# Message normalisation of a two-layer GNN kernel: moved from ScalarE to VectorE

### What does this kernel compute?

```python
ei, ej = (e[0], e[1])
x = jnp.concatenate((h[ei], h[ej], d2), axis=-1)
msg = jax.nn.silu(x @ mW1 + mb1)
msg = _layer_norm(msg, ln_g, ln_b)          # (msg - mu) * rsqrt(var + eps) * g + b
msg = jax.nn.silu(msg @ mW2 + mb2)
agg = jax.ops.segment_sum(msg, ei, num_segments=h.shape[0])
y = jnp.concatenate((h, agg), axis=-1)
y = jax.nn.silu(y @ uW1 + ub1) @ uW2 + ub2
x1 = layernorm(x + h + y)                   # h is x
# second layer: mean over neighbours of x1, a linear layer with relu, residual, layernorm
```

### Which lines change?

The four per-tile ACT instructions (scale and bias, 128x256 each) go, with the `shift` instruction that made their bias and its semaphore. DVE does the same arithmetic, (row - mean) * inverse root, in four in-place instructions after the last Newton step, ahead of `pre` of the next quad. PE waits on the same semaphore as before, now raised by DVE.

```diff
@@ ACT
-            def norm(q, par):
-                ac.wait_ge(s["shift"], q + 1)
-                for u in range(QT):
-                    last = nc.scalar.activation(act[:, par, u, :], act[:, par, u, :], ACT.Identity,
-                                                bias=shift[:, par, u:u + 1], scale=nwt[:, par, 3, u:u + 1])
-                last.then_inc(s["norm"], 1)
-
...
                 if live(q - 1, QUADS):
                     message(q - 1, 1 - par)
-                if live(q, QUADS):
-                    norm(q, par)
@@ DVE, end of norm
                 dve.wait_ge(s["newt"], (q + 1) * NEWTON_OPS)
-                if later(q, 2):
-                    dve.wait_ge(s["norm"], q - 1)
-                nc.vector.scalar_tensor_tensor(out=shift[:, par, :], in0=m[:, 4], scalar=-1.0, in1=nwt[:, par, 3],
-                                               op0=ALU.mult, op1=ALU.mult).then_inc(s["shift"], 1)
+                for u in range(QT):
+                    last = nc.vector.tensor_scalar(act[:, par, u, :], act[:, par, u, :], m[:, 4, u:u + 1],
+                                                   nwt[:, par, 3, u:u + 1], ALU.subtract, ALU.mult)
+                last.then_inc(s["norm"], 1)
```

More of the change, by code:

```diff
@@ L217, in gnn @@
         nwt = sb("nwt", [P, 2, 4, QT])
-        shift = sb("shift", [P, 2, QT])
         tnum_i = sb("tnum_i", [P, CHUNKS], i32)
@@ L288, in gnn @@
         EDGE = [["staged", "gat0", "gat1", "loc0", "loc1", "wgt0", "wgt1", "hott", "qexp", "pre", "silu", "bst", "mom", "newt",
-                 "shift", "norm", "ztr", "zev", "mm", "msg", "add0", "add1", "oh", "rank", "sel", "base", "prod", "posf", "sidx"],
+                 "norm", "ztr", "zev", "mm", "msg", "add0", "add1", "oh", "rank", "sel", "base", "prod", "posf", "sidx"],
                 ["hot", "agg", "acc"]]
```

### Where does the old version spend its time?

One profiled execution on the slowest core, in us unless ns is written; L12 is line 12 of the kernel. 1 busy time (PEld: TensorE's weight loads), 2 busy tenths in 40 slices (PEclk: granted clock), 3 DMA queues, 4 the chain that ended last, 5 costly groups with the idle time before them and its releaser, 6 DMA issues.

```text
span 5003.7 us, 78162 instructions
## 1 busy us (share of the span) xinstructions
PE 3701.3 (74%) x15597; PEld 2734.1 (55%) x15598; DVE 2915.6 (58%) x11562; ACT 1379.0 (28%) x2573; POOL 2583.9 (52%) x2725
## 2 busy tenths in 40 slices
PE   6877777777777777777777777677894777777775
PEld 3455555555555566666666666455583444444444
DVE  5655555555555666666666666466555555545555
ACT  0244444444444444444444444100030000000003
POOL 0066556565565555555555555100004777777753
PEclk9987777777777889999889999899997888888888
DMA  2333222332332444444444444666403333333323
GB/s 54 103 93 93 90 92 91 92 94 90 91 92 92 124 133 138 137 138 136 137 136 139 137 139 135 160 190 185 143 1 114 105 105 105 105 104 105 105 77 104
DMA packets 281644, 563.52 MB, mean 113 GB/s; under 512 B 57407, under 2 KB 128659, under 8 KB 281583
## 3 DMA queue, kind: packets, MB, share of 16 engines
q0 software_dynamic: 124416, 343.51, 22.6%
q1 hardware_dynamic: 150772, 212.91, 15.0%
q10 hardware_dynamic: 6395, 6.40, 0.6%
HBM read 423.51 MB, written 139.08 MB: 112 GB/s over the span
## 4 chain that ended last, share of the span: by engine, by line
PE 62%; DMA 10%; ACT 10%; issue 9%; DVE 4%; DVEq 2%; POOL 1%; SPq 1%; ACTq 1%; POOLq 0%
PE ps L774 16%; PE ps L762 10%; ACT arena L955 8%; PE ps L881 8%; PE ps L802 8%; PE ps L749 8%; DMA arena<-x_tab,esrc 7%; PE ps L884 2%; PE ps L775 2%; PE ps L711 2%; PE ps L832 2%; DMA arena<-msg_tab 1%; PE ps L738 1%; POOL arena L604 1%; DMA arena<-x_tab 1%
## 5 line engine op out<-in xcount | busy, mean ns | idle before, releaser
L582 POOL DMA_INDIRECT msg_tab<-arena,sidx x880 | 865.3, 983 | 892.8 <-ACT arena L973 662.0
L572 POOL DMA_INDIRECT arena<-p_tab,idx x880 | 864.3, 982 | 556.6 <-DVE idx L1328 288.4
L604 POOL DMA_INDIRECT arena<-x_tab,esrc x832 | 789.2, 949 | 299.1 <-issue 142.9
L749 PE MATMUL ps<-ident,arena 128*128 128x128 f32 x1760 | 388.3, 393 | 727.7 <-ACT arena L955 727.7
L881 PE MATMUL ps<-arena 128*125 x1760 | 661.3, 464 | 337.8 <-DMA arena<-x_tab,esrc 296.1
L774 PE MATMUL ps<-w,arena 128*128 128x256 f32 x3520 | 894.7, 387 | 0.9 <-ACT arena L964 0.9
L1356 DVE BATCH_NORM_STATS2 bst<-arena 128x6 f32<-128x256 f32 x880 | 331.2, 418 | 879.2 <-ACT arena L949 879.1
L749 PEld LDWEIGHTS ps<-ident,arena 128*128 128x128 f32 x1760 | 308.5, 204 | 813.2 <-ACT arena L955 613.7
L802 PE MATMUL ps<-arena 128*125 128x256 f32 x2180 | 640.6, 430 | 122.2 <-DVE arena L1461 92.7
L881 PEld LDWEIGHTS ps<-arena 128*125 128x125 f32 x1760 | 378.9, 225 | 603.3 <-issue 516.9
L774 PEld LDWEIGHTS ps<-w,arena 128*128 128x128 f32 x3520 | 608.4, 193 | 125.0 <-ACT arena L964 1.3
(11 more groups left out here) (199 smaller groups left out, 4248.0 us busy)
## 6 DMA issues: line engine op xcount, KB each, us to landing
arena<-msg_tab SPq DMA_DIRECT2D x545, 264.0 KB
arena<-loc_tab SPq DMA_DIRECT2D x220, 125.0 KB
arena<-p_tab,idx POOLq DMA_INDIRECT x880
msg_tab<-arena,sidx POOLq DMA_INDIRECT x880
arena<-x_tab,esrc POOLq DMA_INDIRECT x832, 2.8
arena<-x_tab SPq DMA_DIRECT2D x50, 128.0 KB, 2.0
arena<-in_x_dram SPq DMA_DIRECT2D x50, 112.0 KB
p_tab<-arena SPq DMA_DIRECT2D x50, 112.0 KB
```

The costliest lines, as they stand in the source:

```text
L572: pool.indirect_dma_start(out=gat[:, par, u, 0:D], out_offset=None, in_=p_tab[:, :], in_offset=bass.IndirectOffsetOnAxis(ap=idx[:, par, u: ...
L582: pool.indirect_dma_start(out=msg_tab[part][:, :], in_=msg[:, par, u, :], in_offset=None, out_offset=bass.IndirectOffsetOnAxis(ap=sidx[:, ...
L604: pool.indirect_dma_start(out=ring[:, tile % RING, 0:D], out_offset=None, in_=x1_tab[:, :], in_offset=bass.IndirectOffsetOnAxis(ap=esrc[:, ...
L749: last = nc.tensor.transpose(ps[:, PZ + h, u * P:(u + 1) * P], act[:, par, u, h * P:(h + 1) * P], ident[:, :])
```

### How long did it take before?

| | |
|---|---|
| time, median of 3 runs | 5003.13 us (5003.01 to 5013.02) |
| profiled execution: time, and its span | 5005.49 us, 5003.7 us |
| first and last L955 (first stage) | 246.1 us, 3168.0 us |
| busy in the span: PE, DVE, ACT, POOL | 74%, 58%, 28%, 52% |
| 300 to 1600 us, 100 quads without visits: busy PE, DVE, ACT, POOL | 952.1, 714.5, 556.4, 779.9 us; granted clock 0.79 |
| 2100 to 3000 us, 66 quads with visits: busy PE, DVE, ACT, POOL | 690.0, 608.0, 371.1, 521.3 us; granted clock 0.91 |
| one indirect DMA on POOL (L582 / L572), idle between two in a row | 983 / 982 ns, 0.30 us |
| L955, four a quad | 589 ns each |
| chain of waits, 700 to 728 us | PE 76%, ACT L955 14.8% |
| PE from the start of the transposes to its last matmul (chain of waits): quad from 712.27 us; quads from 2009.03 and 2022.84 us (2 and 3 visits) | 10.07 us; 10.29 and 11.08 us |
| L762, expansion of a quad, from 714.03 us; from 2012.22 us | 3.62 us; 1.89 us |

### What happened to the run time?

Run time went down by 8.1%.

The kernel after takes 4598.22 us (median of 4 runs, 4593.76 to 4608.68), the kernel before 5003.07 us. The ratio is 0.919, 95% interval 0.9169 to 0.921. The prediction was 4580 us with a range of 4460 to 4700 us.

A forecast was written before the change was run, and what follows sets the result against it. PE, waiting for ACT's normalisation, was taken to bound the first stage; afterwards PE, DVE and POOL lie near 10 to 11 us a quad. Gains of 246 us without visits and 177 us with them sum to 423 us: 4580 us, range 4460 to 4700.

The forecast's parts named there:

- this wait and this order: First stage: PE stands 3.48 us a quad before its transposes because ACT's normalisation is ordered behind the message silu.
- The cost on DVE: Four added DVE normalisation instructions, from 0.334 us each of a like operation, about 1.4 us a quad, not behind the message.
- The new bound without visits: First-stage quads without visits: DVE's loop some 9.4 us, POOL 10.2; quad falls from 13.0 to 10.8 us, 246 us in all.
- The quads with visits: First-stage quads: about 11 us with two visits, only 0.8 us gained with three; average 13.64 becomes 12.0, 177 us.
- The sum: First-stage gains with and without visits together: 423 us, giving 4580 us.
- The other side: DVE's normalisation holds back POOL's indirect DMAs or following addition and silus: 0.3 us more a quad, about 5070 us; slower 0.02.
- PE's clock: PE's expansion in quads without visits: a shorter pause may bring the higher clock, but PE then no longer bounds.

### Why was the prediction right, and which of its terms were not?

**The cause of the gain.** The normalisation stood behind the previous quad's message silu in ACT's order, that silu waits for PE's multiplications, and PE waits for the normalisation: every quad had a piece in which PE waited for ACT because ACT had waited for PE. Before, PE lost 347.9 us in 100 quads on it. The proof is the kernel before with nothing but ACT's order changed, the normalisation ahead of the message silu and still on ACT: 4606.61 us against 5003 us, ratio 0.9186 (0.9158 to 0.9214), with the whole change at 0.919. Neither less work on ACT nor DVE's shorter instructions are needed for a gain of this size. But the two equal ratios are in part chance. The kernel after lost some 70 us by the place in which the code of its longer DVE loop came to lie, as told below. With that code moved it took 4527.58 us, 79 us less than the kernel with only ACT's order changed, which has no such loss; so the move to DVE is worth something on top of the order. The prediction named this wait and this order, and that part held.

**The cost on DVE.** The prediction took 1.4 us for four instructions, from 0.334 us each of a like operation later in the kernel. Measured were 1.42 us in the quad read at 715.58 us, in front of the next addition as forecast, and on average 1.47 us a quad (155.5 us for 424 instructions, 300 to 1400 us). The cost hides in the quads without visits, since DVE there waits for gathered rows (114.7 us in 106 quads).

**The new bound without visits, mis-sized.** The prediction had DVE's loop at 9.4 us and POOL's issue of indirect DMAs at 10.2 us and took 10.8 us a quad, above both, without a row for the difference. Measured were 10.4 us (POOL's eight DMAs, 0.99 us each and 0.30 us between two): POOL issued without a pause through 1100 us. With 0.83 us of idle work a quad added on POOL these quads went from 1145.2 to 1226.0 us in all. So the term was 246 us in the forecast and 285.2 us measured. The bound that POOL's own issue sets was met here almost exactly; nothing was to be added to it.

**The quads with visits, mis-sized the other way.** In the second part of the stage PE and DVE also collect stored messages, two or three visits a quad. Forecast were about 11 and 13 us, 12.0 on average, and a gain of 177 us. Measured were 10.8 us with two visits and 12.45 us with three, as good as forecast or better, and yet only 136.4 us were gained, because one quad in four took 15.65 us. DVE's loop had become eight instructions longer and lay elsewhere in the program (instructions 1199 to 1548; before 1165 to 1506). Cut into stretches of 128 instructions, it touched four of them instead of three, and the instruction queue carried 156 packets instead of 36, five of 8 KB more at each turn of the loop, while DVE stood 3.0 us on average. With 96 instructions put once ahead of the loop, so that it touches three again, the packets fell to 37, the pause went, and the kernel took 4527.58 us: 57.7 us less in these quads and 17.6 us less in the last visits. With 64, which leaves it on four, it took 4591.96 us. In the kernel before the same 64 instructions brought the packets and pauses of 4.0 us on average, but cost 2.8 us in these quads, because DVE's wait for ACT had covered them: it fell from 176.9 to 121.5 us in 800 us. So the change laid the pause open as well as causing it. The prediction had not looked at where the code lies. That the place of the code brings the packets and the pause is shown; where exactly the limit lies is not, as a cut into stretches of 256 instructions, of which the loop touches three where it pauses and two where it does not, sorts the kernels in the same way.

The Trainium skill, Runtime: NRT & Kernel Launch, section Instruction fetch mechanics, says that instructions are fetched in sequence into a small store and that a taken branch to a target outside what is held forces a fetch before execution goes on. The traces agree with that: packets and pause come together at the loop's turn in the four kernels with 156 or 158 packets, and are both missing in the three with 36 or 37.

**The sum.** The first stage gave 285.2 + 136.4 = 421.6 us against 423 us forecast: two errors of 40 us that cancelled, which is luck. The last visits, behind that stage, then gave 20.6 us back, which the forecast had not, and so 4598 us stand for 4580. The forecast time was better than its terms.

**The other side.** The prediction's way to a slower kernel was that the normalisation on DVE holds back POOL's DMAs or the work behind it. A new pause on DVE did come, but by its code and not by holding back POOL: the gathers' issue went from 970 to 1001 ns mean in the quads without visits, the scatters' stayed at 983 to 984 ns.

**PE's clock.** The prediction set no time on it. In the quads without visits the granted clock rose from 0.79 to 0.92 and PE's pause ahead of the transposes fell from 3.48 to 0.9 us a quad; eight transposes took 1.97 us at the lower level and 1.09 us at the upper one. But POOL sets the time there and PE still waits 2.3 us a quad for DVE, so the faster clock did not shorten these quads. The kernel with only ACT's order changed had the clock at 0.94 and the same POOL-bound quads. What the clock did in the quads with visits was not separated.

### What carries over to other kernels?

Read an in-order engine's queue for work that waits on the engine which waits for it: moving one instruction group ahead of such a wait was worth 8% here, and the engine on which it ran 79 us more, 1.7%, where the code of both kernels lay well. When a wait goes, the next bound is often an engine that looked half idle: count its issues with the gap between them, 8 x 1.30 us here. And after any edit of a long hardware loop compare the instruction packets of the profile's DMA queues; if they have risen by a few a turn, try the loop in another place before judging the edit: here 96 instructions ahead of it were enough and 64 were not.

### What did the runs show of the hardware that was not expected?

- A DVE loop of 342 to 350 instructions ran without added packets where it touched three stretches of 128 instructions, and with five packets of 8 KB more a turn where it touched four. From 1900 to 2700 us the pause was 3.0 us on average, at most 3.7 us, in the kernel after and 4.0 us, at most 4.8 us, in the kernel before with its code moved. Five placements in seven kernels are consistent with this cut, counted from the start of DVE's program, and with one into stretches of 256 instructions (two against three); the capacity was not measured.
- The time of the last visits goes with the place of their loop too, though no packets are added. In the three kernels in which DVE's loop for it (81 instructions) lies within one stretch of 128 instructions, these visits took 421.9, 427.0 and 424.9 us; in the four in which it crosses into a second, 442.5, 442.8, 441.1 and 447.3 us, with the granted clock of PE at 0.90 for 0.93 to 0.94 where it was read. Whether the place of this loop is the cause was not tested by itself.
- With both loops placed without added packets, the kernel with DVE's normalisation took 4527.58 us and the one with ACT's, put ahead of the message, 4606.61 us. The quads with visits make it (1295.0 and 1388.2 us); those without went the other way (1147.3 and 1133.8 us). That the 2.07 us of ACT in place of 1.42 us, ahead of a message silu which POOL waits for, account for the difference is argued from the traces, not tested.
